# A graph layer's gather phase: bank copies one piece later, clears behind the products, and a new order of VectorE's sums

### What does this kernel compute?

```python
x_n = layernorm(x)                       # 6250 nodes, 256 features
# graph convolution over 206250 edges (src, dst); messages are summed by src
ys = xs @ w1_s * inv;  yv = einsum('nud,uv->nvd', xv, w1_v) * inv
es, ev = ys[dst], yv[dst]                # gather one row of 256 for each edge
m0a = wA * es * sh0
m0b = wD * einsum('eud,ed->eu', ev, sh1) * INV_SQRT3     # the "dots"
m1a = wB[:, :, None] * es[:, :, None] * sh1[:, None, :]
m1b = wC[:, :, None] * ev * sh0[:, :, None]
ns = segment_sum(concat([m0a, m0b]), src, N)             # 512 columns a node
nv = segment_sum(concat([m1a, m1b]), src, N)
...
x = x + graph(x_n, ...) + attention(x_n, ...)
x = x + experts(layernorm(x), ...)       # two of eight experts, gelu between two products
```

### What does the change do?

ScalarE's copy of a bank for piece w comes half a group later in its program: the copy ahead of a group's dots is now that of the piece before, and one more copy stands after the loop. TensorE clears the next bank after a piece's products instead of ahead of them, and its wait ahead of the products asks for one copy fewer. GpSimd's gather into a buffer waits for one product fewer of the group that used the buffer. VectorE takes each step's sums of the last group's dots one place sooner in its order: `dot1` ahead of `sources`, `dot2` ahead of `top`, `dot3` ahead of `vectors`.

```diff
@@ -1241,7 +1241,7 @@
             def gather(it, k):
                 s = TP * it + k
                 pool.wait_ge(pay_ld[k], 32 * it + 32)
-                free(pool, prod, 3 * (s + 1 - TP))
+                free(pool, prod, 3 * (s + 1 - TP) - 1)
                 free(pool, dot_rdy, s + 1 - TP)
                 for t in range(TP):
                     pool.nop(nofuse=True)
@@ -1315,7 +1315,7 @@
                 dve.tensor_tensor(blocks(k)[:, :, 7], whole, pay[k][:, :, 2 * MUL:3 * MUL], ALU.mult
                                   ).then_inc(msg_rdy, 1)
 
-            ring_steps(dve, (sources, 0), (dot1, 1), (top, 0), (dot2, 1), (vectors, 0), (dot3, 1), (raised, 0))
+            ring_steps(dve, (dot1, 1), (sources, 0), (dot2, 1), (top, 0), (dot3, 1), (vectors, 0), (raised, 0))
 
         @block.scalar
         def _(act):
@@ -1341,13 +1341,16 @@
                                ).then_inc(evicted, 1)
 
             def older(it, k):
+                s = TP * it + k
+                if not isinstance(s, int) or s:
+                    evict(2 * s - 1)
+
+            def newer(it, k):
                 evict(2 * (TP * it + k))
-
-            def newer(it, k):
-                evict(2 * (TP * it + k) + 1)
 
             act.wait_ge(cleared, 4)
             ring_steps(act, (older, 1), (dot, 0), (newer, 1))
+            evict(2 * NS - 1)
             evict(2 * NS)
 
         @block.tensor
@@ -1368,8 +1371,7 @@
                     now = pe.value_load(here[0:1, bass.ds(w, 1)].bitcast(I32), min_val=0, max_val=3 * 512)
                     then = pe.value_load(ahead[0:1, bass.ds(w, 1)].bitcast(I32), min_val=0, max_val=3 * 512)
 
-                    free(pe, evicted, w - 1)
-                    clear(e.ring[:, bass.ds(then, 512)])
+                    free(pe, evicted, w - 2)
                     if h == 0:
                         pe.wait_ge(hot_rdy, 2 * s + 2)
                         pe.wait_ge(msg_rdy, s + 1)
@@ -1377,6 +1379,8 @@
                         mm = pe.matmul(e.ring[:, bass.ds(now, 512)], hot[k][:, t], msg[k][:, t], start=False,
                                        stop=(t % 2 == 1), skip_group_check=True)
                     mm.then_inc(summed, 1)
+                    free(pe, evicted, w - 1)
+                    clear(e.ring[:, bass.ds(then, 512)])
 
             ring_steps(pe, (window, 0))
```

### What does the profiler show before the change?

The page is one execution under the profiler, slowest core; times in us unless marked ns, Lnnn a source line. Parts: engine busy times, 40 slices in busy tenths (PEclk is TensorE's granted clock), DMA queues, the critical chain, the costliest instruction groups (busy, mean ns, idle before and its releaser), DMA issues. The chain is left out here.

```text
span 5186.3 us, 105328 instructions
## 1 busy us (share of the span) xinstructions
PE 4215.1 (81%) x16426; PEld 2353.3 (45%) x16427; DVE 3757.5 (72%) x8164; ACT 3198.2 (62%) x10234; POOL 3409.4 (66%) x3493
## 2 busy tenths in 40 slices
PE   4888999788888888588888888888788888873898
PEld 3666555566666666222222222222222222263566
DVE  8666666788888888577777777777777777757223
ACT  5454333477777776377767777777677777674221
POOL 4777777777777777677777767777776777613500
PEclk9999999999999999799999999999999999995899
DMA  4444444444444443466666666666666666650000
GB/s 135 141 154 154 152 150 152 138 132 135 132 134 132 133 133 125 130 192 191 192 186 190 187 187 187 194 190 193 184 194 187 189 191 187 185 172 14 29 16 26
DMA packets 496921, 781.30 MB, mean 151 GB/s; under 512 B 165703, under 2 KB 269767, under 8 KB 496844
## 3 DMA queue, kind: packets, MB, share of 16 engines
q0 software_dynamic: 159744, 441.38, 25.9%
q1 hardware_dynamic: 337100, 339.03, 24.2%
HBM read 518.04 MB, written 262.02 MB: 150 GB/s over the span
## 5 line engine op out<-in xcount | busy, mean ns | idle before, releaser
L1248 POOL DMA_INDIRECT region_c<-y_d,scratch x1712 | 1704.9, 996 | 705.4 <-issue 441.8
L1377 PE MATMUL ring<-region_c,scratch 128*128 128x512 f32 x3424 | 1739.5, 631 | 434.4 <-DVE region_c L1315 430.2
L545 POOL DMA_INDIRECT sorted_d<-scratch x1616 | 1592.8, 986 | 548.3 <-issue 493.5
L1047 PE MATMUL ring<-scratch 128*128 128x256 f32 x3232 | 897.4, 402 | 246.5 <-DVE scratch L636 153.9
L1377 PEld LDWEIGHTS ring<-region_c,scratch 128*128 128x128 f32 x3424 | 592.5, 193 | 1080.3 <-issue 1080.3
L1331 ACT ACTIVATE bank<-region_c,scratch 128x64 f32<-128x64 f32 x3424 | 954.9, 303 | 37.7 <-DMA region_c<-y_d,scratch 37.7
L1340 ACT ACTIVATE acc<-ring x857 | 507.5, 592 | 705.1 <-PE ring L1377 702.6
L1047 PEld LDWEIGHTS ring<-scratch 128*128 128x128 f32 x3232 | 577.4, 193 | 514.2 <-DVE scratch L636 220.5
L1331 ACT ACTIVATE scratch<-region_c,scratch 128x64 f32<-128x64 f32 x1712 | 574.3, 335 | 0.0
L1304 DVE TENSOR_TENSOR scratch<-bank,scratch 128x256 f32<-128x256 f32 x428 | 181.1, 423 | 400.2 <-ACT bank L1331 398.9
L1277 DVE TENSOR_TENSOR region_c<-region_c,scratch 128x512 f32<-128x512 f32 x428 | 294.4, 688 | 185.6 <-DMA region_c<-y_d,scratch 184.6
(11 more groups left out here) (316 smaller groups left out, 6316.9 us busy)
## 6 DMA issues: line engine op xcount, KB each, us to landing
scratch<-sorted_d SPq DMA_DIRECT2D x856, 262.0 KB
region_c<-y_d,scratch POOLq DMA_INDIRECT x1712
sorted_d<-scratch POOLq DMA_INDIRECT x1616
region_c<-conv_d SPq DMA_DIRECT2D x49, 384.0 KB
conv_d<-acc SPq DMA_DIRECT2D x72, 256.0 KB, 2.4
scratch<-in_a_dram SPq DMA_DIRECT2D x101, 64.0 KB
y_d<-acc SPq DMA_DIRECT2D x49, 128.0 KB
sc_d<-acc SPq DMA_DIRECT2D x49, 128.0 KB
```

The source lines that it names most:

```text
L545: pool.indirect_dma_start(e.sorted_d, bass.IndirectOffsetOnAxis(ap=idx[:, slot:slot + 1], axis=0), rows[:, slot], None).then_inc(put[slot] ...
L1047: mm = pe.matmul(bank_w[s][:, k * D:(k + 1) * D], h2T[h][:, q * P:(q + 1) * P], w3z[:, k], start=True, stop=True)
L1248: pool.indirect_dma_start(y[k][:, t], None, e.y_d, bass.IndirectOffsetOnAxis(ap=pay[k][:, t, DST:DST + 1].bitcast(U32), axis=0)).then_inc( ...
L1377: mm = pe.matmul(e.ring[:, bass.ds(now, 512)], hot[k][:, t], msg[k][:, t], start=False, stop=(t % 2 == 1), skip_group_check=True)
```

### How long did it take before?

| | us |
|---|---|
| median of 3 runs | 5177.17 |
| lowest and highest | 5166.05, 5177.95 |
| the profiled execution's own time | 5188.22 |
| its span | 5186.3 |

### What was expected?

A loop of waits was taken to bound a group at 5.57 us, then GpSimd at 5.14: 0.43 saved over 428 groups, 184 us, gives 4,993; plus some 15 us of jitter, 5,008 us, between 4,930 and 5,110.

### What happened to the run time?

Change in run time: -2.2%.

| | before | after |
|---|---|---|
| median, us | 5177.56 (4 runs, 5166.05 to 5180.98) | 5063.07 (4 runs, 5061.6 to 5067.4) |
| ratio, 95% interval | | 0.9777, 0.9762 to 0.9792 |
| span of the profiled execution | 5186.3 | 5062.3 |

A forecast was written before the change was run, and what follows sets the result against it.

The forecast's parts named there:

- What bounds a group is the loop ScalarE's copy, dots, VectorE's last sum, TensorE's products: Gather phase: waits of 1.63, 0.92 and 0.97 us a group on ScalarE, VectorE, TensorE; copying one piece later opens the loop.
- GpSimd's own time is the next bound: Gather phase: once the loop of waits opens, GpSimd's gathers and their issue bound a group, 5.02 us.
- That bound is 5.02 us a group, 5.14 with a remaining wait: GpSimd's gathers at 1.25 us each, plus 0.12 us of wait; 0.43 us saved in each of 428 groups, 184 us.
- The 441.8 us put down to "issue": GpSimd's issue time over 1,712 gathers, added to 1,704.9 us of gathers to give 1.25 us each.
- the wait that I kept: GpSimd's wait for sorted rows, 0.43 us a group before, estimated at 0.12 us after as the message comes earlier.
- The group before: Gather phase of the kernel before: 71.8 groups in a steady 400 us, so 5.57 us a group, 2,385 us for all.
- The 15 us given back for jitter from DMA traffic: Allowance for jitter returning from denser DMA traffic, some 15 us, raising the forecast from 4,993 to 5,008 us.
- The sorted rows come earlier as the message does: Sorted rows are asked for when a message is ready; GpSimd's wait for them falls from 0.43 to 0.12 us a group.
- The strongest way to a slower kernel: VectorE blocked by the first sum ahead of the one-hots: If dots are not sooner in half the groups, one-hots' 0.87 us adds there: +186 us, 5,363 us; slower 0.06.

### Why was the prediction right in its number and wrong in the loop that it named?

The prediction was 5,008 us (4,930 to 5,110), faster; measured 5063.07 us, ratio 0.9777 (0.9762 to 0.9792). That the time fell inside the range was in part luck: the edit that the prediction counted on, ScalarE's later copies, brings 9 to 12 us alone. The number held because its floor, GpSimd's own time for a group, is what the kernel after runs at, whichever edit took the waits away.

The main cause of the gain is that GpSimd no longer waits for sorted rows. Before, a loop over three groups held it: the message ready, SyncE's load of new sorted rows into its buffer (5.42 us), the start of the first gather (1.25 us), four gathers (4.93), VectorE's first products (2.57 later) and the message of the group before (2.22 later), 16.4 us or 5.47 a group. In 193 of 420 groups the first gather was late, by 0.82 us. VectorE's new order makes the message 1.19 us sooner after the first products, the lap falls to 15.4 us, and 3 groups are late. GpSimd's idle time beyond the fixed gaps fell from 183 to 23 us. The direct test shortened the same lap elsewhere: the kernel before, with SyncE reading its row numbers ahead of its wait for the message and no other engine touched, ran at a ratio of 0.9873 (0.985 to 0.9895), 64 us faster.

A shorter lap is not enough by itself. With the third sum of the dots taken ahead of the vector products, and nothing else changed in the kernel before, GpSimd's waits fell to 30 us, but its gathers took 1092 ns on average and not 996, and the kernel took 5196.65 us, 34 us more than before. In the kernel after they took 1018 ns, which gives back only 37.5 us of the 160 us of waits gained.

Point by point:

- *What bounds a group is the loop ScalarE's copy, dots, VectorE's last sum, TensorE's products.* This step failed. The waits named were there, but they were not what set the time. With the later copies alone, VectorE's wait for the dots fell from 314.6 us in 1,900 us to 23.9 in 1,600, and the kernel gained 9 us by the medians and 12 by the ratio (0.9976, 0.9964 to 0.9988). With the copies put back in the kernel after, that wait was 274.9 us in 1,600 and the kernel still 70 to 74 us faster than before (ratio 0.9857, 0.9839 to 0.9874). TensorE, VectorE and ScalarE each had 1.0 to 1.6 us of idle time a group, and their waits on one another fell into it.
- *GpSimd's own time is the next bound.* Right: in the kernel after it has 23 us of waits in the phase, and with three gathers a group in place of four the kernel took 4895.3 us. (That is 168 us less by the spans, not the 240 to 300 that a bound by TensorE would give: GpSimd waited again, 285 us.) The traffic is not the bound: with gathers that bring half of the columns it fell from 200 to 146 GB/s and the kernel was slower, 5127.01 us.
- *That bound is 5.02 us a group, 5.14 with a remaining wait.* Sized too low; measured 5.32 in a steady stretch, 5.35 as 2287.6 us over 428 groups. The 441.8 us put down to "issue" were divided among all 1,712 gathers, 0.258 us each. But the gap is 0.305 us before every gather, and the profile labels some of these gaps with a DMA or VectorE instead: 0.19 us a group. And a gather took 1018 ns, not 996: 0.09 us a group. Of the wait that I kept, 0.12 us, 0.05 was left. 0.19 + 0.09 less 0.07 is the 0.21 us missed. The group before was sized too low as well, at 5.57 us; it was 2410.3 / 428 = 5.63. So a group gained 0.29 us and not 0.43, 123 us in all and not 184: two sizes that were too low, and the second hid a part of the first. The 15 us given back for jitter from DMA traffic hid some more; no run shows such a term, and with less traffic the kernel was not faster.
- *The sorted rows come earlier as the message does.* The mechanism was right, and it was the main one, though it stood in the prediction as a side remark of 0.31 us a group. Measured, GpSimd's waits fell by 160 us, 0.37 a group.
- *The strongest way to a slower kernel: VectorE blocked by the first sum ahead of the one-hots.* It did not come. Even with the copies put back, where VectorE waited 274.9 us for dots at just this place, the kernel gained.
- The looser gate of the gather did nothing: in both traces the products that it waits for were done 10 us or more before the gather began. The later clears were not tried alone; whatever they do lies within the 70 to 74 us that the change brings without the copies. TensorE is not on the lap, and between 2600 and 4200 us no wait of VectorE was put down to TensorE, before or after.

The two parts alone gave 9 and 70 us by the medians (12 and 74 by the ratios), together 114.5. The change without the copies already has GpSimd all but free of waits (31 us); with the copies it had 7 us less of waits and 18 us less of gather time (1760.1 to 1742.4). These 25 us are not the whole of the 41 between the two ratios; the two kernels were not measured side by side, and the remaining 16 us stay open. Why the gathers became shorter was not tested by itself; the part on the hardware says what bears on it.

### What carries over to other kernels?

Look for the engine whose instructions follow each other at the fixed gap, and take the gaps from its idle time: where almost nothing is left, as with 23 of 2287.6 us here, its own work sets the time, and waits on other engines are slack, however long they look. Its busy plus idle time alone does not show this, since it is the length of the phase in any case. Count a loop with its DMA legs, register reads and semaphore, over all the groups that it spans (three here, with four buffers); here reading two row numbers before a wait in place of after it was worth 64 us. Take an engine's floor from start to start in the timeline, since a plain gap can be labelled with a releaser.

### What did the runs show of the hardware?

The length of a gather on GpSimd depends on what VectorE does beside it. Undisturbed it took 0.946 us. In the kernel after:

```profile
3402.21 1.09 POOL L1248 DMA_INDIRECT region_c<-y_d,scratch  x1 [0.30 <-issue]
...
3402.73 0.95 DVE L1284 TENSOR_TENSOR region_c<-region_c,scratch 128x768 f32<-128x768 f32 x1
...
3403.60 1.00 DVE L1294 TENSOR_TENSOR region_c<-region_c,scratch 128x768 f32<-128x768 f32 x1
3403.60 0.94 POOL L1248 DMA_INDIRECT region_c<-y_d,scratch  x1 [0.30 <-DMA scratch<-sorted_d]
```

The gather at 3402.21 would end at 3403.16, but the product of 768 columns, both inputs in SBUF, has begun at 3402.73; it ends at 3403.30, 0.57 us after that product's start. I took for each of the 1,712 gathers the VectorE instruction that had begun last 0.93 us after the gather's start. Where it was L1284, 317 of 369 gathers were longer by over 0.05 us, and these ended 0.567 us (median) after the product's start; where it was L1294, the other product of 768 columns, 51 of 73 were longer; where it was L1309, the second sum of the dots, which has one input in PSUM, none of 588. With the third sum moved alone, the mean went from 996 to 1092 ns, 164 us in all, and GpSimd's program was the same, so VectorE's order does set it: in that kernel 395 of the 398 gathers beside L1294 were longer. The Trainium skill, SBUF — State Buffer, section "Who interferes with whom", says that a VectorE instruction with two SBUF inputs contends with a GpSimd instruction that reads SBUF. The trace of the kernel after agrees for the two products of 768 columns and for L1309, but two counts do not fit. The product of 512 columns (L1277) also has both inputs in SBUF, and none of 249 gathers beside it was longer. And with the third sum moved alone, 241 of 313 gathers beside that sum (L1315), which has one input in PSUM, were longer, with a mean of 1050 ns over the 313. So which access of the gather is held up, and by what, stays open.

Halving the bytes of the gathers made them longer on GpSimd (1018 to 1062 ns). They may land sooner and so meet VectorE's products at another point; that was not tested.

From the last packet of a load to the start of the gather that waited for it went 1.25 us (median); from the message to SyncE's first DMA issue 0.84 us with a row number read in between, 0.17 us without (medians).
